# Tile 1's attention placed in tile 0's LayerNorm wait, router logits transposed, Gelus and roundings interleaved anew

**Profile.** The page is one execution under the profiler, slowest core; times in us unless marked ns, Lnnn a source line. Parts: engine busy times, 40 slices in busy tenths (PEclk is TensorE's granted clock), DMA queues, the critical chain, the costliest instruction groups (busy, mean ns, idle before and its releaser), DMA issues.

```text
span 148.5 us, 2437 instructions; the slowest of 8 cores (147.1 to 148.5 us)
## 1 busy us (share of the span) xinstructions
PE 136.9 (92%) x918; PEld 120.5 (81%) x918; DVE 85.4 (58%) x201; ACT 70.7 (48%) x125; POOL 29.4 (20%) x35
## 2 busy tenths in 40 slices
PE   6899997998969999999999999999999999999910
PEld 6678875867758899988988998999899899899900
DVE  3043873471899989663386542659745545445490
ACT  5044687649951373572945453433444343443100
POOL 8100089544498500000000000004000000000040
PEclk9999999869999999999999999998999999999995
DMA  7699999003460699100000466760500000000004
GB/s 93 211 312 300 316 339 339 25 2 98 127 205 4 126 286 264 35 0 4 0 0 0 109 265 248 292 228 0 148 0 0 0 0 0 4 2 0 0 0 141
DMA packets 6363, 16.80 MB, mean 113 GB/s; under 512 B 816, under 2 KB 1840, under 8 KB 6352
## 3 DMA queue, kind: packets, MB, share of 16 engines
q1 hardware_dynamic: 6352, 16.65, 37.2%
HBM read 15.53 MB, written 1.11 MB: 112 GB/s over the span
## 4 chain that ended last, share of the span: by engine, by line
PE 69%; DVE 17%; ACT 5%; DMA 3%; issue 2%; SPq 1%; DVEq 0%; ACTq 0%
PE up_ps L759 26%; PE m L777 16%; PE acc L777 13%; DVE h_lo L1045 4%; DMA x_t<-xt 3%; PE up_ps L567 3%; DVE h_gelu L1054 2%; DVE dn_lo L909 2%; DVE ln_stats L926 2%; PE m L743 1%; DVE x1t_lo L995 1%; PE m L728 1%; ACT h_gelu L460 1%; DVE ln_var_eps L936 1%; DVE x_tok L947 1%
## 5 line engine op out<-in xcount | busy, mean ns | idle before, releaser
L1045 DVE TENSOR_TENSOR h_lo<-h_gelu,h_hi 128x512 fp32r<-128x512 f32 x36 | 26.3, 736 | 20.3 <-ACT h_hi L471 20.2
L471 ACT ACTIVATE h_hi<-h_gelu 128x512 fp32r<-128x512 f32 x36 | 22.5, 632 | 26.0 <-DVE h_gelu L1054 19.3
L460 ACT ACTIVATE h_gelu<-up_ps 128x512 f32<-128x512 f32 x36 | 21.5, 597 | 24.9 <-PE up_ps L759 24.1
L1054 DVE TENSOR_TENSOR h_gelu<-h_gelu,gates 128x512 f32<-128x512 f32 x32 | 23.6, 740 | 14.1 <-ACT h_gelu L460 14.1
L759 PE MATMUL up_ps<-x1t_hi,up_hi 128*128 128x512 f32 x72 | 29.2, 405 | 0.9 <-DVE x1t_lo L995 0.9
L759 PE MATMUL up_ps<-x1t_hi,up_lo 128*128 128x512 f32 x72 | 28.9, 402 | 0.0
L358 POOL TENSOR_TENSOR ln_rstd<-ln_var_eps,mhalf 128x2 f32<-128x2 f32 (+1 forms) x9 | 6.7, 758 | 106.0 <-DVE ln_var_eps L936 106.0
L759 PE MATMUL up_ps<-x1t_lo,up_hi 128*128 128x512 f32 x72 | 22.9, 399 | 0.0
L777 PE MATMUL acc<-dn_hi,h_hi 128*128 128x256 f32 x72 | 20.6, 287 | 1.3 <-DVE h_lo L1045 1.2
L777 PE MATMUL m<-dn_hi,h_lo 128*128 128x256 f32 x72 | 20.5, 285 | 0.0
L777 PE MATMUL m<-dn_lo,h_hi 128*128 128x256 f32 x72 | 20.5, 285 | 0.0
(11 more groups left out here) (143 smaller groups left out, 176.1 us busy)
## 6 DMA issues: line engine op xcount, KB each, us to landing
gates<-gate_dram SPq DMA_DIRECT2D x16, 512.0 KB, 8.7
gates<-up_t SPq DMA_DIRECT2D x5, 384.0 KB, 12.4
gates<-down_t SPq DMA_DIRECT2D x5, 384.0 KB, 13.1
x_t<-xt SPq DMA_DIRECT2D x4, 256.0 KB, 6.4
x_tok<-xt_prefix SPq DMA_DIRECT2D x2, 512.0 KB, 6.7
out<-out_tok SPq DMA_DIRECT2D x3, 256.0 KB, 3.3
h_gelu<-up_t SPq DMA_DIRECT2D x1, 384.0 KB, 9.0
h_gelu<-down_t SPq DMA_DIRECT2D x1, 384.0 KB, 10.1
```

Source lines behind the costliest of these rows:

```text
L460: act.activation(h_gelu[:, (NE * t + u) % NHG, :], up_ps[u % NUP][:, :], ACT.Gelu).then_inc(gelu_done, 1)
L471: act.activation(h_hi[:, u % RING, :], h_gelu[:, g % NHG, :], ACT.Copy).then_inc(hi_done, 1)
L1045: dve.tensor_tensor(h_lo[:, u % RING, :], h_gelu[:, (NE * t + u) % NHG, :], h_hi[:, u % RING, :].bitcast(F32), ALU.subtract).then_inc(lo_d ...
L1054: dve.tensor_tensor(held, held, gates[:, r, :], ALU.mult)\
```

**Old kernel.**

| what | value |
| --- | --- |
| median of three runs | 150.07 us |
| the profiled execution | 150.19 us |
| its span, slowest core (core 6) | 148.5 us |
| TensorE busy | 136.9 us, 92% |
| VectorE, ScalarE, GpSimd busy | 85.4, 70.7, 29.4 us |
| 16.0 to 23.1 us: TensorE busy, granted clock | 6.24 us, 1.00 |
| 23.1 to 38.2 us | 14.31 us, 0.89 |
| 38.2 to 45.5 us | 6.09 us, 1.00 |
| 45.5 to 66.0 us | 20.43 us, 1.00 |

**Computes.**

```python
# x: (4, 2048, 256); one head's q, k, v of 16, repeated 16 times
def attn(ids, qkv_w, qkv_b, proj_w, proj_b):
    qkv = ids @ qkv_w.T + qkv_b
    q, k, v = jnp.split(qkv, 3, axis=-1)
    wei = jnp.einsum('btd,bsd->bts', q, k)
    wei = jnp.where(tril, wei, 0.0)               # causal, no softmax
    out = jnp.tile(jnp.einsum('bts,bsd->btd', wei, v), (1, 1, 16))
    return out @ proj_w.T + proj_b

def ffn(x, ...):                                  # 2 shared, 16 routed experts, top 4
    probs = jax.nn.softmax(xt @ router_w.T, axis=-1)
    topk_p, topk_i = jax.lax.top_k(probs, 4)
    gate = zeros.at[..., topk_i].add(topk_p)
    act = gelu(xt @ up.T) * gate                  # shared experts without gate
    return act @ down.T, summed over the experts

x = layernorm(x + attn(x)); x = layernorm(x + ffn(x))
```

**Change tried.** Tile 1's qkv products go ahead of tile 0's projection; its transposes, scores, states and the products within and across chunks go between and behind tile 0's x1 transposes; of the fills, five stay at this place. Two copies change engines (kv from VectorE to ScalarE, tok from ScalarE to VectorE), and tile 1's attention gets other banks. The router's logits are no longer a product with `both_parts`: the two parts are transposed, and VectorE adds them with a reduction. ScalarE's order of Gelus, splits and roundings is new, the second chunk's splits and those of the gates included.

```diff
@@ banks
-        logits = m1[:, 0:NCH * NRT].rearrange("p (c j) -> p c j", c=NCH)
-        expd = m1[:, 2 * P:2 * P + NCH * NRT].rearrange("p (c j) -> p c j", c=NCH)
+        logits = m1[:, NCH * LG:NCH * (LG + NRT)].rearrange("p (c j) -> p c j", c=NCH)
+        expd = m1[:, NCH * (LG + NRT):NCH * (LG + 2 * NRT)].rearrange("p (c j) -> p c j", c=NCH)
...
-        att = [(m0, m1, up_ps[1], m2, acc[0], acc[1]), (up_ps[2], acc[0], m2, m0, acc[1], acc[0])]
+        att = [(m0, m1, up_ps[1], m2, acc[0], acc[1]), (up_ps[2], acc[1], up_ps[0], up_ps[0], acc[0], acc[1])]
@@ GpSimd: order of the low parts
-            for c, k in parts[:-2]:
+            for c, k in parts[:6]:
                 split_low(c, k)
             for a, b in PAIRS:
                 rstd(ln1, 1, a, b)
-            for c, k in parts[-2:]:
+            for c, k in parts[6:]:
@@ ScalarE: new helper and order
+            def front_kv(p):
+
+                for g in range(NB):
+                    rows = slice(g * BLOCK, g * BLOCK + KV)
+                    act.activation(block_tokens(kv_t[:, :], g), block_rows(att[p][QKV_PS], g, 0, KV), ACT.Identity,
+                                   bias=b_kvq[rows, :]).then_inc(kv_done, 1)
...
             act.wait_ge(consts, CONSTS)
+            act.wait_ge(proj_in, 16)
+            act.activation(rt_st[:, :, 0:NRT], w_rout, ACT.Copy).then_inc(rt_hi_done, 1)
             front_state()
             act.wait_ge(wst_ps, 1)
             act.activation(w_st[:, :], wst_ps_bank[:, C:2 * C], ACT.Copy).then_inc(wst_hi_done, 1)
             for i in range(2):
                 front_o(0, i)
-            act.wait_ge(proj_in, 16)
-            act.activation(rt_st[:, :, 0:NRT], w_rout, ACT.Copy).then_inc(rt_hi_done, 1)
             split(0, 0)
-            split(0, 1)
+            front_q(1)
+            front_kv(1)
             centre(0)
             centre(1)
             scale(0)
@@ -513,32 +520,31 @@
             centre(3)
             scale(3)
             front_x1(0)
+            split(0, 1)
+            front_o(1, 0)
             split(1, 0)
-            front_q(1)
+            front_o(1, 1)
             front_lgt(0)
             split(1, 1)
+            split(2, 0)
             front_exp(0)
-            front_tok(1)
-            split(2, 0)
-            split(2, 1)
-            front_gate(0)
-            split(3, 0)
-            split(3, 1)
             for k in range(2):
                 act.wait_ge(w_split[IN_GELU][k], 1)
             gelu(0, 0)
-            front_o(1, 0)
             gelu(0, 1)
-            front_o(1, 1)
+            split(2, 1)
+            front_gate(0)
+            gelu(0, 2)
+            split(3, 0)
+            split(3, 1)
             high(0, 0)
+            gelu(0, 3)
             high(0, 1)
             split(4, 0)
-            gelu(0, 2)
+            gelu(0, 4)
             split(4, 1)
-            gelu(0, 3)
             split(5, 0)
-            gelu(0, 4)
             split(5, 1)
             gelu(0, 5)
@@ TensorE: logits, opening, front
             def front_logits(p):
-                pe.wait_ge(both_done, 1)
                 pe.wait_ge(lgt_done, p + 1)
                 for c in range(NCH):
-                    mm = pe.matmul(logits[:, c, :], lg_t[0:LG, tokens[c]], both_parts[:, :], start=c == 0, stop=c == NCH - 1)
+                    mm = pe.transpose(m1[:, c * LG:(c + 1) * LG], lg_t[0:LG, tokens[c]], ident[0:LG, 0:LG])
                 mm.then_inc(logits_ps, 1)
...
             def opening():
+                pe.wait_ge(w_split[0][0], 1)
+                up_part(0, 0, 0)
                 pe.wait_ge(rt_split, 1)
                 pe.wait_ge(x1lo_done, 1)
-                pe.wait_ge(x1hi_done, KH)
-                pe.wait_ge(w_split[0][0], 1)
-                up_part(0, 0, 0)
+                lgt_part(0, 0)
                 pe.wait_ge(x1lo_done, KH)
-                lgt_part(0, 0)
                 lgt_part(0, 1).then_inc(lgt_ps, 1)
-                up_part(0, 0, 1).then_inc(up_done, 1)
-                front_tok(1)
-                front_scores(1, (0, 1))
+                residual(1, range(NCH))
                 front_logits(0)
-                front_scores(1, (2, 3))
-                up(0, 1)
-                front_ds(1)
-                front_gatet(0)
-                up(0, 2)
-                for i in range(2):
-                    front_within(1, i)
-                for i in range(2):
-                    front_across(1, i)
-                residual(1, range(NCH))
                 for i in range(2):
                     front_proj(1, i)
+                up_part(0, 0, 1).then_inc(up_done, 1)
+                up(0, 1)
+                up(0, 2)
+                front_gatet(0)
                 for u in range(3, 5):
                     up(0, u)
                 down(0, 0)
...
             residual(0, (2,))
-            keep(2, up_ps[0])
+            front_qkv(1)
             front_proj(0, 0)
             residual(0, (3,))
             front_proj(0, 1)
-            front_qkv(1)
-            keep(8, up_ps[0])
+            keep(5, up_ps[0])
+            front_tok(1)
+            front_scores(1)
             front_x1t(0, (0, 1))
-            keep(2, up_ps[0])
+            front_ds(1)
             front_x1t(0, (2, 3))
-            keep(2, up_ps[0])
+            for i in range(2):
+                front_within(1, i)
+            for i in range(2):
+                front_across(1, i)
             opening()
@@ VectorE: new helper, logits, order
+            def front_tok(p):
+
+                dve.wait_ge(tok_ps, p + 1)
+                dve.tensor_copy(k_tok[:, :, :], tokens_kv(att[p][TOKENS], 0)).then_inc(tok_done, 1)
+                dve.tensor_copy(v4[:, p, :, :, 0:HS],
+                                tokens_kv(att[p][TOKENS], 1).unsqueeze(2).to_broadcast([P, NCH, NQ, HS])).then_inc(tok_done, 1)
+
...
                 dve.wait_ge(logits_ps, p + 1)
+                ps = m1[:, 0:NCH * LG].rearrange("p (c k j) -> p c j k", c=NCH, k=2)
+                dve.tensor_reduce(logits, ps[:, :, 0:NRT, 0:2], AX.X, ALU.add).then_inc(logits_done, 1)
+                dve.wait_ge(logits_done, p + 1)
...
+            front_tok(1)
             dve.wait_ge(ln1.rstd_done, NCH)
             dve.tensor_scalar(x1_tok[:, 0, 2, :], projected(0, 2), ln1.moments[:, 2, 0:1], ln1.rstd[:, 2:3],
                               ALU.subtract, ALU.mult).then_inc(ln1.done, 1)
-            front_kv(1)
+            front_mask(1)
+            front_state(1)
             dve.wait_ge(rt_hi_done, 1)
             dve.tensor_tensor(rt_st[:, :, QD:QD + NRT], w_rout, rt_st[:, :, 0:NRT].bitcast(F32), ALU.subtract)\
                 .then_inc(rt_split, 1)
             front_x1lo(0)
-            router_shift(0)
-            router_gate(0)
-            front_mask(1)
-            front_state(1)
             front_o(1, 0)
             front_o(1, 1)
+            router_shift(0)
+            front_moments(1, 0)
+            router_gate(0)
+            front_moments(1, 1)
             split_low(*BY_DVE[0])
-            front_moments(1, 0)
             low(0, 0)
             low(0, 1)
-            front_moments(1, 1)
             for i in range(2):
                 front_x1(1, i)
```

More of the change, by code:

```diff
@@ L122, in build @@
         rt_st = sb("rt_st", [P, KH, P], F32R)
-        both_parts = sb("both_parts", [LG, NRT])
         mhalf = sb("mhalf", [P, NCH])
@@ L156, in build @@
         pre_kv_done, b_kept_done = sem("pre_kv_done"), sem("b_kept_done")
-        both_done, still = sem("both_done"), sem("still")
+        still, logits_done = sem("still"), sem("logits_done")
         neg_done, centred, x1_by_act = sem("neg_done"), sem("centred"), sem("x1_by_act")
@@ L601, in front_tok @@
                 pe.wait_ge(kv_done, NB * (p + 1))
-                if p == 1:
-                    pe.wait_ge(ln1.done, X1_DVE)
                 for c in range(NCH):
@@ L644, in front_ds @@
                 if p > 0:
-                    pe.wait_ge(x1_by_act, 2)
                     pe.matmul(ps[0:HS, 0:HS], k_tok[:, 0, :], v4[:, p, 0, 0, HS:2 * HS], start=True, stop=False)
@@ L657, in front_scores @@
                 if p == 1:
-                    pe.wait_ge(x1_by_act, len(BY_ACT))
+                    pe.wait_ge(o_split, 2)
                 for c in chunks:
@@ L668, in front_within @@
                 if p == 1:
-                    pe.wait_ge(o_split, 2)
+                    pe.wait_ge(centred, len(BY_ACT))
                 for c in (2 * i, 2 * i + 1):
@@ L696, in residual @@
                     elif p == 1 and c == 0:
-                        pe.wait_ge(state_done, 2)
+                        pe.wait_ge(centred, 2)
                     elif p == 1 and c == 2:
-                        pe.wait_ge(tok_done, 4)
+                        pe.wait_ge(ln1.done, X1_DVE)
                     for h in range(KH):
@@ L1085, in _ @@
             dve.memset(v4[:, 1], 0.0).then_inc(v4_zeros, 1)
-            dve.wait_ge(consts, FIRST_CONSTS)
```

(1 more changed line is left out.)

**Forecast.** Bound by tile 0's LayerNorm wait, then by TensorE from 23 us: 5.1 us removed less 2.1 us later start left 3.0; with two smaller opposing terms, gain 3.3, so 146.8 us, range 145.5 to 148.5.

**After the run.** The edit saved 3.1% of the run time.

The changed kernel takes 145.27 us (median of four runs, 144.74 to 146.21) beside 150.22 us for the kernel before in the same series: a ratio of 0.9686, interval 0.9640 to 0.9732, so 4.7 us less. The forecast was 146.8 us; 145.27 lies 0.2 us under its lower bound, less than the 0.7 us by which the interval reaches to either side.

The account below looks back on a forecast made before the run.

Parts of the forecast that it names:

- From 23 us on TensorE sets the pace, so work taken off is worth its length: On TensorE from 23 us: claimed its queue alone bounds the kernel, so 5.1 us removed there counts in full.
- The sum of moved work: TensorE's queue behind 23 us: 4.6 us of tile 1's attention and about 0.5 us of logits leave, 5.1 in all.
- What it pays ahead: TensorE between 18.30 and 23.12 us: 7.0 us of work in 4.8, so the first up product starts 2.1 late, near 25.2.
- The step from 3.0 to 3.3 us: End of the sum: 3.0 us left after the late start; two smaller opposing terms follow, then a gain of 3.3 us.
- a small term that the wait before the first down product mostly absorbs: Tile 0's first Gelus and roundings run earlier on ScalarE; the 0.72 us wait for h_lo mostly absorbs it or moves earlier.
- The wait for the transposed gates: Before up product 3: the gates wait on VectorE behind a moments pass, some 1 us of idle.
- The logits: Router's logits on TensorE: 1.06 us of eight small passes become four transposes, about 0.5 us less.
- The loss was expected to shift ahead of the opening: Granted clock of 0.89 between 23.1 and 38.2 us: its loss moves ahead with the small products rather than vanishing; no size.

**Why the forecast of a gain was right and its size too small.**

**The main cause: two reorderings that brought nothing and about 1 us singly.** The time fell by 4.7 us because tile 1's attention left TensorE's queue in the opening and ScalarE's first Gelus, with their 1.28 us table load, left the place behind the gate copy and three splits of weights. The start of up product 10 of tile 0 (counted from 0), behind which TensorE hardly waits any more, shows it on core 7: 60.79 us before; 60.69 with only ScalarE's new order; 60.96 with that order and tile 1's rstd, a step of its LayerNorm, earlier on GpSimd; 60.48 with everything changed except ScalarE's order; 56.82 with all. By the cores' spans the change without ScalarE's order brought some 1 us (146.2 us by the median, against 147.2 before and 142.6 after), 0.6 of it from tile 1's logits. Its TensorE stood 4.14 us for a Gelu, and its clock fell with that, which is priced below. The other parts of the change, such as the two copies that changed engines and the other banks, were not tried by themselves.

**Why ScalarE's order alone brought nothing.** With the Gelus early but the attention in place, up product 3 (the first behind the opening) came at 37.39 us, against 38.24 before and 33.11 after, and up product 5 at 43.02 instead of 45.53; by up product 10 the lead was gone. The first routed expert's down products waited for h_lo, the low part of the Gelu's result, which was ready at 52.12 us (52.22 before, 48.25 after). Ahead of it on VectorE stand tile 1's LayerNorm (the moments, and x1, its result) and the gate products, and on GpSimd tile 1's rstd (the LayerNorm's reciprocal deviation) and the low parts of weights. Tile 1's second moments pass started at 40.74 us there and at 32.61 in the kernel after, where tile 1's projection stands early in the opening. With rstd earlier too the gate products started earlier, but beside GpSimd they took 2.3 us each, and h_lo was ready at 52.40. That the projection's earlier place frees this third chain is read from the traces; no run moved it alone.

**"From 23 us on TensorE sets the pace, so work taken off is worth its length" was the step that failed.** Core 7 and core 0 of the kernel before show that it was not alone: from the first up product to up product 3 core 7 had 14.31 us busy in 15.13, with a granted clock of 0.89, and core 0 had 12.95 us busy in 14.90 at the full clock. 1.4 us of busy time less shortened the stretch by 0.2 us; the rest became waiting, most of it (1.29 us, against 0.16 on core 7) ahead of the transposes of the router's gates. On both cores these start 8.4 us behind the first up product, and still 8.3 behind it in the kernel after; each time it is VectorE's gates that end the wait. From there the kernel before needed 6.7 us to up product 3. TensorE's own work filled all but 0.66 us of them, and beside it ScalarE ran the gate copy, two splits, the table load, a Gelu and o_st (a part of tile 1's attention), for which tile 1's projections waited those 0.66 us. The kernel after needs 0.36 us. So nearly all of the 6.47 us that the opening lost lie behind the gates' transposes. The queue was paced by TensorE and by the gates and ScalarE's late Gelus together. In this the forecast had luck: taking the work off TensorE brought about 1 us by itself and 4.7 only because ScalarE's order, which the forecast priced at next to nothing, changed with it.

**The sum of moved work was right.** 4.6 us of attention and 0.5 us of logits were to leave the stretch. TensorE's busy time there fell by 6.69 us (14.31 to 7.62); 1.36 of that is the clock (14.31 less core 0's 12.95), so 5.3 is work.

**What it pays ahead was overestimated.** The opening was to start 2.1 us late and near 25.2 us; it started 1.34 us late, at 24.45. The moved attention fills 3.94 us in its new place (1.36, 0.51 and 2.07) and not 4.6: the state products, read as 0.9 us from a stretch with a granted clock of 0.89, take 0.5 at the full clock. With eight more fills the opening came 2.04 us later on core 7 and the kernel took 1.5 to 1.6 us more, so this stretch is on the path at nearly its full length now.

**The step from 3.0 to 3.3 us had no sum.** 5.1 less 2.1 us left 3.0; 1 us was to be lost at the gates, so the earlier Gelus would have had to bring 1.3, a size that was never given.

**ScalarE's order was mis-sized.** The forecast called it a small term that the wait before the first down product mostly absorbs. Putting it back cost 3.3 to 3.6 us, though up to some 2.5 of them are a clock that fell to 1.2 GHz with the idle that the late Gelu made (up products 3 and 4: 5.25 us against some 2.8); no run separates the two. The wait for h_lo before the first down product did not shrink either: it grew from 0.68 to 1.66 us on core 7, and VectorE, which makes h_lo, had itself stood 1.76 us for ScalarE's rounding.

**The wait for the transposed gates was right**: about 1 us forecast, 1.04 measured. It was no new loss on every core, as core 0 of the kernel before had 1.29 us there.

**The logits were mis-sized.** Only tile 0's 0.5 us was counted. Tile 1's are made where TensorE never idles and gave another 0.6 us (1.06 to 0.46). With the old products put back in the changed kernel, spans were 1.6 to 2.2 us longer: 0.6 for tile 1 and 1.2 for tile 0, of which 0.3 are the products less VectorE's reduction. The other 0.9 are small VectorE instructions held beside GpSimd: a two-column addition took 1.68 us instead of 0.19 ahead of the gates, while a copy that is held in the changed kernel was not.

**The clock did not move, it stayed up.** The loss was expected to shift ahead of the opening. After the change the stretch 24.45 to 33.11 us has a granted clock of 1.00, and the one ahead of it, 16.00 to 24.45, shows 1.00 too, though the small products now stand there. Worth it was little by itself: the 0.2 us between cores 7 and 0 above.

**What was given back.** From up product 3 to 10 the changed kernel takes 23.71 us where the old one took 22.55. TensorE waits for h_lo three times there (1.66, 0.21 and 0.41 us; before, 0.68 and 0.50). The first wait is the one with ScalarE's rounding ahead of it, above. The other two come behind VectorE's first two gate products, which take 3.93 us, and the h_lo behind them, 2.34: the early work on VectorE meets GpSimd's low parts. With rstd put back behind two low parts, the gate products started 3.7 us later and the kernel was only 1.0 us slower. That GpSimd is what makes them slow is read from which of them overlap, in four kernels; no run took GpSimd's work away.

**What to carry to other kernels.**

When one engine looks 95% busy in a stretch, compare cores or runs that had different clocks there: if less busy time gives the same length, a second chain is as long, and both must be shortened together before either pays in full, and a third may show behind them, as h_lo did here. Look then for what stands between a producer and its first consumer in a third engine's queue, here a table load and splits ahead of a Gelu. Work moved earlier on VectorE gains only what it does not lose by running beside GpSimd.

**What the hardware showed.**

Beside a GpSimd subtraction of 128x768, VectorE's product or difference of 128x512 with both inputs in SBUF took up to 2.34 us instead of 0.69, and GpSimd's own went from 1.8 to 2.3 us: in the kernel before with the new ScalarE order and rstd early, GpSimd's two last parts start 2.25 us apart (47.33 and 49.58), and VectorE's instructions beside them take 2.3 us each, so the two seem to take turns. The Trainium skill, "SBUF — State Buffer", section "Who interferes with whom", says that a VectorE instruction with two SBUF inputs contends with a GpSimd instruction that reads SBUF. The same page, section "SBUF: two separate sides", says that whichever starts first gets the shared pair of ports for its whole instruction. The traces agree: such instructions are slow where they overlap, and on both engines. Some small ones are held until GpSimd's instruction is over. The addition on two columns took 1.68 us with the old logits put back and 0.19 in the kernel after, and ended at 31.41 us where GpSimd's low part ended at 31.39; in the kernel after a copy of 128x16 took 0.74 us where it took 0.17 before, and ended at 31.71 beside GpSimd's 31.68. Others are not: a MAX8 took 0.17 us and a MATCH_REPLACE8 0.16 us, beside GpSimd and without it.

The Gelu's table load takes 1.28 us in every kernel here. The Trainium skill, "ScalarE: Activation LUTs", section "What ACT_TABLE_LOAD costs", has about 1283 ns for it, and the trace agrees. The page adds about 1380 ns of drain to every switch; the trace differs there: in the kernel before the load starts 0.01 us behind the split ahead of it (33.60 and 0.83; 34.44), and in the kernel after the Gelu starts 1.29 us behind the load's start (29.10 and 30.39).

An idle of 4.14 us on TensorE was followed by products at a granted clock of 0.50, the 1.2 GHz level, from 37 to 42 us (0.63 us where 0.40 is usual), while 1.66 us of idle in the kernel after was not.
